# The first layer norm's normalisation on ScalarE as x * rstd + shift, with shift made on GpSimd

**Profile.** One profiled execution on the slowest core, in us unless ns is written; L12 is line 12 of the kernel. 1 busy time (PEld: TensorE's weight loads), 2 busy tenths in 40 slices (PEclk: granted clock), 3 DMA queues, 4 the chain that ended last, 5 costly groups with the idle time before them and its releaser, 6 DMA issues.

```text
span 295.9 us, 5447 instructions
## 1 busy us (share of the span) xinstructions
PE 244.3 (83%) x1384; PEld 177.7 (60%) x1384; DVE 191.8 (65%) x611; ACT 116.6 (39%) x343; POOL 140.2 (47%) x199
## 2 busy tenths in 40 slices
PE   1688999999999999999998562999999999995000
PEld 1345758697887969788886351566565666663000
DVE  3554798999999999978888840344444444452194
ACT  2014455443635245462713302455454555552000
POOL 0332552416548274544427420165666667666070
PEclk9999999999999999999999865799999999999555
DMA  6999995000000000003701293233222222221477
GB/s 158 289 336 349 349 324 158 2 1 11 28 9 21 9 18 21 18 21 102 220 0 50 68 135 66 61 94 95 72 74 65 61 63 70 55 57 36 140 227 213
DMA packets 39962, 30.69 MB, mean 104 GB/s; under 512 B 4652, under 2 KB 36408, under 8 KB 39928
## 3 DMA queue, kind: packets, MB, share of 16 engines
q1 hardware_dynamic: 35640, 25.28, 30.3%
q0 software_dynamic: 2560, 4.22, 4.8%
q10 hardware_dynamic: 1728, 0.79, 1.9%
HBM read 21.79 MB, written 9.54 MB: 106 GB/s over the span
## 4 chain that ended last, share of the span: by engine, by line
PE 58%; DVE 9%; POOL 9%; DMA 8%; issue 8%; SPq 4%; ACT 1%; POOLq 0%; DVEq 0%
PE bank L672 9%; PE bank L876 8%; PE bank L761 7%; POOL routed_rows L600 6%; PE bank L715 6%; PE bank L693 6%; PE bank L893 3%; PE bank L773 3%; PE bank L702 3%; DMA sorted_rows<-xs_all,pos_all 2%; PE bank L733 2%; PE bank L679 2%; DMA x_all<-in_L_attn_x 2%; DVE w_gu L1371 2%; SPq L424 2%
## 5 line engine op out<-in xcount | busy, mean ns | idle before, releaser
L600 POOL DMA_INDIRECT routed_rows<-xs_all,ids_out x48 | 47.0, 978 | 29.2 <-issue 12.4
L1355 DVE TENSOR_TENSOR xs_all<-xs_all,bank 128x256 f32<-128x256 f32 x48 | 20.2, 421 | 56.5 <-ACT xs_all L1068 55.6
L876 PE MATMUL bank<-w_gu,xs_all 128*128 x96 | 52.5, 629 | 2.4 <-ACT xs_all L1063 1.7
L893 PEld LDWEIGHTS bank<-arena,xs_all 128*128 128x128 f32 x192 | 26.9, 190 | 25.7 <-issue 25.5
L550 POOL TENSOR_TENSOR arena<-arena 128x512 f32<-128x512 f32 x16 | 20.2, 1265 | 37.7 <-issue 31.1
L559 POOL DMA_INDIRECT sorted_rows<-xs_all,pos_all x32 | 32.3, 1009 | 10.7 <-issue 6.8
L672 PE MATMUL bank<-arena,w_qk 128*128 128x512 f32 x64 | 33.6, 628 | 1.1 <-ACT arena L935 0.9
L761 PE MATMUL bank<-ht,w_sgu 128*128 128x256 f32 x128 | 33.3, 384 | 1.2 <-DVE sh_act_t L1244 1.2
L1068 ACT ACTIVATE xs_all<-bank 128x256 f32<-128x256 f32 x48 | 18.4, 384 | 34.2 <-PE bank L876 34.2
L893 PE MATMUL bank<-arena,xs_all 128*128 x192 | 29.4, 276 | 1.2 <-DVE xs_all L1362 1.2
L715 PEld LDWEIGHTS bank<-arena 128*128 128x128 f32 x160 | 21.3, 191 | 7.2 <-issue 6.5
(11 more groups left out here) (121 smaller groups left out, 458.7 us busy)
## 6 DMA issues: line engine op xcount, KB each, us to landing
w_gu<-in_L_ffn_routed_gate_w SPq DMA_DIRECT2D x4, 1024.0 KB, 11.4
w_gu<-in_L_ffn_routed_up_w SPq DMA_DIRECT2D x4, 1024.0 KB, 11.9
xs_all<-sorted_rows SPq DMA_DIRECT2D x48, 64.5 KB, 1.9
x_all<-in_L_attn_x SPq DMA_DIRECT2D x8, 256.0 KB, 5.4
w_gu<-routed_rows SPq DMA_DIRECT2D x8, 256.0 KB, 4.8
out<-x_all SPq DMA_DIRECT2D x8, 256.0 KB, 2.8
sorted_rows<-blank SPq DMA_DIRECT2D x21, 64.5 KB, 2.3
sorted_rows<-blank ACTq DMA_DIRECT2D x12, 64.5 KB, 3.8
```

The costliest lines, as they stand in the source:

```text
L600: nc.gpsimd.indirect_dma_start(out=routed_rows, out_offset=bass.IndirectOffsetOnAxis(ap=ids_out[:, r:r + 1], axis=0), in_=rows_out[:, r], ...
L876: nc.tensor.matmul(bank[2 + b.k % 2][:, :], rows_t[:, b.k % 2], w_gu_flat[:, bass.ds(at[b.k] * (2 * F // (FC * D)), 2 * F)], start=True, s ...
L893: last = nc.tensor.matmul(bank[6 + b.k % 2][:, 0:D], r_act_t[:, b.k % 2, ch], w_down_flat[:, bass.ds(at[b.k] + ch * D, D)], start=(ch == 0 ...
L1355: V.tensor_tensor(r_act[:, b.k % 2], r_silu[:, b.k % 2], bank[2 + b.k % 2][:, F:2 * F], ALU.mult).then_inc(c_act, 1)
```

**Timings so far.**

| | us |
|---|---|
| time before, median of 3 runs | 299.86 |
| the three runs | 299.86, 296.42, 300.3 |
| span of the profiled execution, its own time in the profile | 295.9 |
| TensorE matmul busy | 244.3 (83%) |
| VectorE busy | 191.8 (65%) |
| GpSimd busy | 140.2 (47%) |
| ScalarE busy | 116.6 (39%) |

**Task.**

```python
def _layernorm(x, axis=-1, eps=1e-05):
    m = jnp.mean(x, axis=axis, keepdims=True)
    v = jnp.var(x, axis=axis, keepdims=True)
    return (x - m) / jnp.sqrt(v + eps)

# sa, ca, ga, sb, cb, gb: rows made from the condition c, one set per batch
h = _layernorm(x, axis=-1) * (1 + ca) + sa
x = x + ga * _L0_attn_ref(h, L0_attn_w_q, L0_attn_w_k, L0_attn_w_v)     # causal attention with rotary embedding
h = _layernorm(x, axis=-1) * (1 + cb) + sb
x = x + gb * _L0_ffn_ref(h, ...)      # a shared SwiGLU expert plus one of 32 routed experts per token
return x
```

**Change tried.** VectorE's four `tensor_scalar` instructions per batch, (x - mean) * rstd, are replaced for the first layer norm by four ScalarE activations, x * rstd + shift. GpSimd makes shift = -mean * rstd with two more small instructions (128x4) per batch. ScalarE's instructions stand between the last tanh of batch b-3 and the copies of the probabilities of batch b-1. New semaphores order the three engines. The second layer norm stays on VectorE.

```diff
@@ -196,6 +196,8 @@
         mean_var = sb("mean_var", [P, 2, TILES, 2])
         var_eps = sb("var_eps", [P, 2, TILES])
         rstd = sb("rstd", [P, 2, TILES])
+        neg_mean = sb("neg_mean", [P, TILES])
+        shift = sb("shift", [P, TILES])
         neg_max = sb("neg_max", [P, TILES])
         row_sum = sb("row_sum", [P, 2, TILES])
         row_inv = sb("row_inv", [P, TILES])
@@ -295,6 +297,9 @@
         aggr_done = sem("aggr_done")
         eps_done = sem("eps_done")
         rstd_done = sem("rstd_done")
+        neg_mean_done = sem("neg_mean_done")
+        rstd1_done = sem("rstd1_done")
+        shift_done = sem("shift_done")
         norm1_done = sem("norm1_done")
         norm2_done = sem("norm2_done")
         t_full = [sem("t_full0"), sem("t_full1")]
@@ -525,7 +530,19 @@
                 pool.wait_ge(aggr_done, layer_norm_turn(b, n))
                 nc.gpsimd.tensor_scalar(var_eps[:, n], mean_var[:, n, :, 1], EPS, None, ALU.add).then_inc(eps_done, 1)
                 pool.wait_ge(eps_done, layer_norm_turn(b, n))
-                nc.gpsimd.tensor_tensor(rstd[:, n], var_eps[:, n], minus_half[:, :], ALU.pow).then_inc(rstd_done, 1)
+                if n == 1:
+                    nc.gpsimd.tensor_tensor(rstd[:, n], var_eps[:, n], minus_half[:, :], ALU.pow).then_inc(rstd_done, 1)
+                    return
+
+
+                if b.k >= 1:
+                    pool.wait_ge(norm1_done, b.count(1, 0))
+                nc.gpsimd.tensor_scalar(neg_mean[:, :], mean_var[:, 0, :, 0], -1.0, 0.0, ALU.mult, ALU.add
+                                        ).then_inc(neg_mean_done, 1)
+                nc.gpsimd.tensor_tensor(rstd[:, 0], var_eps[:, 0], minus_half[:, :], ALU.pow).then_inc(rstd1_done, 1)
+                pool.wait_ge(neg_mean_done, b.count(1, 1))
+                pool.wait_ge(rstd1_done, b.count(1, 1))
+                nc.gpsimd.tensor_tensor(shift[:, :], neg_mean[:, :], rstd[:, 0], ALU.mult).then_inc(shift_done, 1)
 
             def value_weights(b):
 
@@ -975,6 +992,17 @@
                     act.wait_ge(t_full[bk], before + 1)
                 modulated_out(b, "n2", ht2, 2)
 
+            def normalise_first(b):
+                act.wait_ge(shift_done, b.count(1, 1))
+                if b.k >= 2:
+
+                    bk, before = use_of("n1", b + -2)
+                    act.wait_ge(t_full[bk], before + 1)
+                for j in range(TILES):
+                    last = nc.scalar.activation(normed[:, b.k % 2, j], x_all[:, b.k, j], ACT.Identity,
+                                                bias=shift[:, j:j + 1], scale=rstd[:, 0, j:j + 1])
+                last.then_inc(norm1_done, 1)
+
             def first_out(b):
                 if b.k >= 2:
 
@@ -1019,6 +1047,8 @@
                     exponentials(b + -1, 3)
                 if in_range(b + -3, NB):
                     shared_tanh(b + -3, 3)
+                if in_range(b + 1, NB):
+                    normalise_first(b + 1)
                 if in_range(b + -1, NB):
                     probs_out(b + -1, 2)
                     probs_out(b + -1, 3)
@@ -1094,6 +1124,9 @@
                     last = V.bn_stats(stats[:, n, j], x_all[:, b.k, j])
                 last.then_inc(stat_done, 1)
                 dve.wait_ge(stat_done, layer_norm_turn(b, n))
+                if n == 0 and b.k >= 1:
+
+                    dve.wait_ge(shift_done, b.count(1, 0))
                 for j in range(TILES):
                     last = V.bn_aggr(mean_var[:, n, j], stats[:, n, j])
                 last.then_inc(aggr_done, 1)
@@ -1146,21 +1179,16 @@
             for h in range(2):
                 V.tensor_copy(of_pairs[:, :, 1, :, h], of_pairs[:, :, 0, :, 1 - h]).then_inc(w_made, 1)
 
-            def normalise(b, n):
-                dve.wait_ge(rstd_done, layer_norm_turn(b, n))
-                if n == 0 and b.k >= 2:
-
-                    bk, before = use_of("n1", b + -2)
-                    dve.wait_ge(t_full[bk], before + 1)
-                if n == 1 and b.k >= 1:
+            def normalise(b):
+                dve.wait_ge(rstd_done, b.count(1, 1))
+                if b.k >= 1:
 
                     bk, before = use_of("n2", b + -1)
                     dve.wait_ge(t_full[bk], before + 1)
                 for j in range(TILES):
-                    dest = normed2[:, j] if n else normed[:, b.k % 2, j]
-                    last = V.tensor_scalar(dest, x_all[:, b.k, j], mean_var[:, n, j, 0:1], rstd[:, n, j:j + 1],
+                    last = V.tensor_scalar(normed2[:, j], x_all[:, b.k, j], mean_var[:, 1, j, 0:1], rstd[:, 1, j:j + 1],
                                            ALU.subtract, ALU.mult)
-                last.then_inc(norm2_done if n else norm1_done, 1)
+                last.then_inc(norm2_done, 1)
 
             def rope_part(b, n):
                 if b.k == 0 and n == 0:
@@ -1258,7 +1286,7 @@
                 if in_range(b, NB):
                     rope_part(b, 0)
                 if in_range(b + -2, NB):
-                    normalise(b + -2, 1)
+                    normalise(b + -2)
                 if in_range(b + -1, NB):
                     row_max(b + -1, 2)
                 if in_range(b, NB):
@@ -1274,8 +1302,6 @@
                     ranks_out(b + -3)
                 if (b + -3).k == NB - 1:
                     sort()
-                if in_range(b + 1, NB):
-                    normalise(b + 1, 0)
                 if in_range(b + -3, NB):
                     shared_act(b + -3, 2)
                     shared_act(b + -3, 3)
```

**Outcome.** Change in run time: +1.6%.

| | before | after |
|---|---|---|
| time, median, us | 298.83 | 303.29 |
| ratio, with its 95% interval | | 1.0165 (1.0107 to 1.0222) |
| span of the profiled execution, us | 295.9 | 300.8 |
| VectorE busy, us | 191.8 | 183.8 |
| ScalarE busy, us | 116.6 | 128.2 |

The kernel is slower by about 4.9 us (0.0165 x 298.83; the medians differ by 4.46 us). The interval leaves no doubt that it is slower, and leaves open whether by more than 2%. The median before is 298.83 us here, and not 299.86, as a fourth run of 297.79 us has joined the three. VectorE was relieved of 8.0 us, ScalarE took on 11.6 us.

A forecast was written before the change was run, and what follows sets the result against it. TensorE was taken to set the pace. Minus 0 to 1 us from filling, plus 0 to 1.5 from the probabilities, plus 0 to 1 from the start summed to no change that matters: 299.6 us, between 296.2 and 301.8.

The forecast's parts named there:

- TensorE sets the pace, and VectorE's time is off the path; 0 to 1 us to win while the pipeline fills: Steps from 43 to 151 us: TensorE always busy, relieving VectorE wins nothing; between 25 and 43 us about 1 us at most.
- The first batch queues behind the copy of the gates, 0 to 1 us: At the start, batch 0's normalisation waits in ScalarE's queue behind the gates' copy, adding 0 to 1 us.
- The activations ahead of the probabilities, 0 to 0.2 us a step, 1.5 us at most: In each step, four activations delay the probabilities' copies by 1.1 us, mostly into slack; 0 to 0.2 us remains.
- The slack of 1.0 us: Between the probabilities' copy and TensorE's product behind a projection: about 1.0 of the activations' 1.1 us is absorbed.
- The rival that the prediction held for the strongest: Activations at 0.4 us each, probabilities 0.8 to 0.9 us late in seven steps, about 306 us; 3% for over 2% slower.
- The price of one activation, 1.14 us for four: ScalarE's four new 128x128 activations, priced from the nearest row, four scaled copies, which took 1.14 us.
- GpSimd's extra work fits into its idle time: GpSimd's two small extra instructions fit into its 8 idle us of a step.

**Why the prediction was wrong.**

The prediction said "no change that matters", 299.6 us with 296.2 to 301.8; measured were 303.29 us, 1.0165 (1.0107 to 1.0222) of the time before. The main cause is where ScalarE's in-order queue holds the four new activations: behind the first copy of the gates at the start, which costs about 2.3 us, and ahead of the copies of the probabilities in six later steps, which costs about 2.2 us together. The prediction had both terms in its sum and put them too low, at 0 to 1 and 0 to 1.5 us; those are the steps that failed. (Its range was also narrower than its terms: both at their upper ends make 2.5 us, 302.4 us from its 299.86.) With batch 0 put back on VectorE and the activations moved behind the copies the kernel took 1.0002 (0.9969 to 1.0035) of the time before. With one of the two mended alone the timed runs gave 1.0113 (1.0045 to 1.018) and 1.0083 (1.004 to 1.0126), which overlap the change's interval, so the price of each rests on the traces, one for each kernel:

| | us to the transposes of batch 7, counted from TensorE's first matmul |
|---|---|
| kernel before, first trace, clock 1.00 throughout this part | 114.00 |
| kernel before, second trace, with a half-clock stretch | 116.06 |
| the change (half-clock stretch, as in all rows below) | 120.04 |
| batch 0 back on VectorE | 117.90 |
| batch 0 on ScalarE ahead of the gates' copy | 117.92 |
| activations behind the probabilities' copies | 117.86 |
| both: batch 0 on VectorE, the rest behind the copies | 115.52 |
| batches 0 and 1 on VectorE, the rest behind the copies | 115.66 |

The half-clock stretch is some 3 us between 22 and 30 us in which TensorE's granted clock was half (6. below). Against the second trace of the kernel before, with the same stretch at half clock, the change costs 120.04 - 116.06 = 3.98 us here, within the interval of the ratio (0.0107 to 0.0222 of 298.83 is 3.2 to 6.6 us).

1. *TensorE sets the pace, and VectorE's time is off the path; 0 to 1 us to win while the pipeline fills.* Right. With the change's two costs taken away, VectorE still relieved of seven batches, the kernel took 1.0002 of the time before: the relief bought nothing that can be measured. The 116.06 - 115.52 = 0.54 us left in the traces are not shown to be a gain. They lie between the transposes of batches 0 and 1, which took 14.11 us (26.84 - 12.73) in the second trace before and 13.54 us (26.92 - 13.38) with both mended. With batch 0 alone put back on VectorE they took 14.10 us (27.00 - 12.90), and up to there that kernel has the same instructions in the same order as the one with both mended.

2. *The first batch queues behind the copy of the gates, 0 to 1 us.* The mechanism was named, its size was wrong. From TensorE's first matmul to the transposes of batch 0 the change took 9.43 us (15.22 - 5.79), the kernel before 7.12 us (13.47 - 6.35), and 7.12 us (12.90 - 5.78) again with this batch put back on VectorE. TensorE stood idle for 2.31 us until ScalarE had copied the gates (0.58 us) and then normalised for 1.65 us. Before, VectorE had done this work beside the wait for the gates and was through at 13.33 us (12.22 + 1.11), when the transposes began at 13.47. The whole of the new instructions lay on the path here, not a part. Put ahead of the gates' copy, the same instructions left 0.37 us of idle time. GpSimd's longer way to the shift wasn't it: the shift was done 2 us before ScalarE used it.

3. *The activations ahead of the probabilities, 0 to 0.2 us a step, 1.5 us at most.* Mis-sized as well: 2.18 us in all (120.04 - 117.86, the second with the activations behind the copies), some 0.36 us for each of the six steps. The slack of 1.0 us was read rightly, the price of what had to fit into it was not. The four took 1.65 us, not 1.14, so about 0.65 us stuck out. Part of that was bridged by the projection's matmuls ahead, which ran until the products started (84.01 + 1.02 = 85.03). A typical step went from 17.8 to 18.1 us, one to 18.4. Behind the two copies the same four instructions cost nothing: there ScalarE had waited 2.73 us for TensorE's value projection in the step of the kernel before, and with the activations moved there it still waited 1.19 us in the same step. The steps were back at the time before, 83.85 us from batch 2 to batch 7. The rival that the prediction held for the strongest, the activations at 0.4 us each and the probabilities 0.8 to 0.9 us late in seven steps, about 306 us, had this mechanism: they took 0.49 us each and TensorE's loads waited 0.83 us. But it counted seven steps for six, and the wait was not lost in full: a step lost 0.2 to 0.6 us.

4. *The price of one activation, 1.14 us for four.* This is the term behind the miss in the steps, and about 0.5 us (1.65 - 1.14) of the miss at the start; the rest there is that no part of the work was hidden. It was taken from the scaled copies, the row nearest in shape. Their instruction has one column of per-token numbers (the scale); the new one has two (scale and bias). ScalarE's groups in the trace before show what the form is worth (columns: shapes, count, busy us, mean ns, idle time before):

```profile
L1075 ACT COPY xs_all<-bank 128x128 f32<-128x128 f32 x48 | 12.7, 265 | 5.4 <-PE bank L893 2.5
...
L994 ACT ACTIVATE xs_all<-bank,score 128x128 f32<-128x128 f32 x32 | 9.1, 371 | 4.0 <-DVE score L1216 4.0
...
L935 ACT ACTIVATE arena<-bank,mod_cols 128x512 f32<-128x512 f32 x8 | 6.2, 778 | 7.5 <-PE bank L664 7.5
...
L964 ACT COPY arena<-bank 128x512 f32<-128x512 f32 x8 | 4.7, 586 | 5.2 <-PE bank L702 5.2
```

A plain copy of 128 columns is 265 ns; with one column of scales 371; a copy of 512 is 586, with scale and bias 778. So the right row was there: 778 - (586 - 265) = 457 ns, as an estimate, for 128 elements with both, against 487 measured. The Trainium skill, page "ScalarE: Activation LUTs", section "What ACT_TABLE_LOAD costs", states 186 ns plus 0.833 ns per element, about 93 ns more for each per-partition column of scale or bias, and an overlap of about 93 ns back to back. By these figures, as an estimate, the new activation takes 186 + 107 + 2 x 93 = 479 ns and four of them about 1.64 us; the trace agrees, with 487 ns and 1.64 to 1.65 us.

5. *GpSimd's extra work fits into its idle time.* Right: with both of the costs above gone, and GpSimd's extra instructions and the new waits still there, the kernel took 1.0002 (0.9969 to 1.0035) of the time before, and from the transposes of batch 2 to those of batch 7 its trace took 83.85 us (121.72 - 37.87), to the hundredth as both traces before.

6. The comparison of the first two traces misleads by about 2 us. The traced execution of the kernel before had TensorE's granted clock at 1.00 through the start; the changed one was at half of it for some 3 us. A second trace of the unchanged kernel has the same stretch, so it may not be put down to the change. In this part these 2.06 us and the 3.98 us make the 6.04 us by which the first two traces differ. Not all of the 2.06 us is the stretch: ahead of it, at a granted clock of 1.00 in both, the six matmuls of batch 0's projections took 4.58 us in the first trace and 5.72 us (18.75 + 1.72 - 14.75, a wait of 0.23 us within) in the second.

**What to carry to other kernels.**

Work moved to an engine with much idle time still takes its place in that engine's program order: look at what stands ahead of it and at what it pushes back, and look for a place ahead of a long wait of that engine. Here the place ahead of ScalarE's 2.73 us wait cost nothing. Price a new instruction from a row of the same engine with the same kinds of operands, then correct for the size, not the other way round. Before a stretch of low clock is put down to a change, trace the unchanged kernel twice.

**What the runs showed of the hardware that was not expected.**

TensorE's granted clock fell to half, that is from 2.4 to 1.2 GHz, for about 3 us, somewhere between 22 and 30 us, in seven of eight traces, and in one of two traces of the very same kernel. Ahead of the fall TensorE was busy for 2.00 of 2.00 us from 20 to 22 us, and it was just as busy there where the clock did not fall. In the trace before that had no fall, the eight matmuls of the value projection took 1.05 us; in the change's they took 1.92 us. What decides whether the fall comes was not found.

The granted clock in the rows does not tell all of TensorE's pace either. In the first trace before it reads 1.00 at the transposes of batch 0 and at those of batch 7, yet the four took 1.08 us there (at 13.47 us) and 0.60 us here (at 120.35 us). Why was not followed.
